# A state-space scan kernel: softplus by its own table, inverse roots by ScalarE, and more exchanged states

## What was changed

1. dt: before, ScalarE took |x| and relu(x) of each projected half, then exp(-|x|) and ln(1+.) over both, and GpSimd added relu and logarithm. Now ScalarE copies the first half out of PSUM with its bias and applies the Softplus function to each half, from a table set of its own, at slot 5 (9 in the first step). dtx is one product of 1024 columns on GpSimd in slot 11 (12 in the first step) instead of two of 512.
2. The inverse roots of the norms: before, ScalarE added eps and GpSimd took the power -0.5. Now ScalarE computes exp(-0.5 ln(v + eps)).
3. More exchanged states: four instead of three in `EXCHANGED_EARLY` and `EXCHANGED_POST`, five instead of four in `EXCHANGED` and `EXCHANGED_ALONE`, four instead of two in `EXCHANGED_POST_ALONE` (the last eight steps).
4. In the first step the two first loads of rows of B and C are issued by SyncE, not by ScalarE. Waits follow these changes.

```diff
--- before.py
+++ after.py
@@ -91,11 +91,12 @@
 PAIRS = STATES // 2
 
 
-EXCHANGED_EARLY = ((2, 15), (8, 4), (11, 8))
-EXCHANGED = ((4, 0), (6, 3), (8, 5), (11, 8))
-EXCHANGED_POST = ((4, 0), (6, 2), (9, 5))
-EXCHANGED_ALONE = ((4, 0), (6, 3), (8, 5), (11, 8))
-EXCHANGED_POST_ALONE = ((7, 3), (10, 7))
+EXCHANGED_EARLY = ((2, 15), (8, 4), (10, 6), (13, 9))
+EXCHANGED = ((4, 0), (6, 2), (8, 5), (11, 7), (13, 9))
+EXCHANGED_POST = ((4, 0), (6, 2), (9, 5), (12, 8))
+EXCHANGED_ALONE = ((4, 0), (6, 2), (8, 5), (11, 7), (13, 9))
+EXCHANGED_POST_ALONE = ((4, 0), (6, 2), (9, 5), (12, 8))
+DTX_SLOT, FIRST_DTX_SLOT = 11, 12
 
@@ -103,6 +104,7 @@
 DW_CUTS = ((0, 3), (3, 6), (6, 9))
 LN_EXP_SET = "natural_log_exp_and_others"
 SILU_SET = "silu_and_others"
+SOFTPLUS_SET = "softplus"
 
 
 class Step:
@@ -284,7 +286,6 @@
         out_w = sb("out_w", [P, HALVES, INNER])
         fc2_w = sb("fc2_w", [P, HALVES, DIM])
         fc2_b = sb("fc2_b", [P, 1])
-        minus_half = sb("minus_half", [P, BLOCKS])
         eps = sb("eps", [P, 1])
         sums = [sb(f"sums{i}", [P, BLOCKS]) for i in range(2)]
         squares = [sb(f"squares{i}", [P, BLOCKS]) for i in range(2)]
@@ -299,8 +300,7 @@
         dt = [sb(f"dt{i}", [P, HALVES, WIN]) for i in range(2)]
         dtx = sb("dtx", [P, HALVES, WIN])
         low_rows = sb("low_rows", [LOW, WIN])
-        dt_lin = sb("dt_lin", [P, HALVES, WIN])
-        dt_exp = sb("dt_exp", [P, HALVES, WIN])
+        dt_lin = sb("dt_lin", [P, WIN])
         skip = sb("skip", [P, HALVES, WIN])
 
         decay = sb("decay", [P, RING, HALVES, WIN])
@@ -345,7 +345,7 @@
 
 
 
-        gate_w, gate_b = dt_lin, dt_exp
+        gate_w, gate_b = xi[0], skip
         x_end = hidden[:, :, :].rearrange("p a n -> p (a n)")
         o_end = yt
         o_t_end = dt[0]
@@ -410,10 +410,7 @@
         s_low = sem("low_ranks_ready")
         s_lowr = sem("low_rows_copied")
         s_dtp = sem("dt_projected")
-        s_lin = sem("dt_positive_part_ready")
-        s_abs = sem("dt_abs_ready")
-        s_e = sem("dt_exp_ready")
-        s_ln = sem("dt_log_ready")
+        s_lin = sem("dt_first_half_copied")
         s_dt = sem("dt_ready")
         s_dtx = sem("dtx_ready")
         s_fill = sem("dtx_in_psum")
@@ -479,7 +476,7 @@
             (fc2_b_in, d["fc2_b"]),
         ]
 
-        SETUP_DVE = 7
+        SETUP_DVE = 6
 
         block = ctx.enter_context(nc.Block())
 
@@ -531,10 +528,10 @@
                 src = xi_dram[b, :, :, win * WIN:(win + 1) * WIN]
                 wait(sp, s_skip, skips)
                 wait(sp, s_xi_st, 16 * (b * PRES + 2 * win + 2))
-                wait(sp, s_dtx, HALVES * (s1 - 1))
+                wait(sp, s_dtx, s1 - 1)
                 wait(sp, s_low, s1)
                 if s1 % WINS == 0:
-                    wait(sp, s_lin, HALVES * s1)
+                    wait(sp, s_dt, HALVES * s1)
                     load_directions_weights(k)
                 sp.dma_start(xi[s1 % 2][:, :, :], src).then_inc(s_xi_in, 16)
 
@@ -584,6 +581,10 @@
                 at = 2 * (m % C_PAIRS)
                 src = bc_dram[s1 % 2:s1 % 2 + 1, 2 * m:2 * m + 2, :, :].broadcast_to((P, 2, 2, WIN))
                 sp.dma_start(bc_rows[:, at:at + 2, :, :], src).then_inc(s_bc[m % C_PAIRS], 16)
+
+            sp.wait_ge(s_setup_dve, SETUP_DVE)
+            for m in (0, 1):
+                load_bc(0, m)
 
             def step(st):
 
@@ -686,7 +687,7 @@
 
                     pe.wait_ge(s_lowr, s1 + 1)
                 else:
-                    pe.wait_ge(s_lin, 2 * s1 + 1)
+                    pe.wait_ge(s_lin, s1)
                 mm(pre_bank[:, :], dt_w[:, a * P:(a + 1) * P], low_rows[0:RANK, :],
                    start=True, stop=True).then_inc(s_dtp, 1)
 
@@ -816,7 +817,7 @@
             conv_alone(2, z_banks[0])
             pe.wait_ge(s_za, 2)
             conv_alone(3, z_banks[1])
-            pe.wait_ge(s_lin, 2)
+            pe.wait_ge(s_dt, HALVES)
             xi_alone(2, pre_bank)
             z_alone(2, post_bank)
             xi_alone(3, z_banks[0])
@@ -875,7 +876,7 @@
                                 in_proj(post_bank, 0, a, s_xip)
                         if n == (9 if st.first else 7):
 
-                            pe.wait_ge(s_lin, 2 * (s + 1) + 2)
+                            pe.wait_ge(s_dt, HALVES * (s + 2))
                             for a in range(HALVES):
                                 in_proj(pre_bank, INNER, a, s_zp)
 
@@ -1059,7 +1060,7 @@
                 elif q // 2 >= 2:
                     wait(act, s_xi_st, 16 * q)
                     wait(act, s_low, q // 2 - 1)
-                    wait(act, s_dtx, HALVES * (q // 2 - 1))
+                    wait(act, s_dtx, q // 2 - 1)
                 silu_in(xi_at(q), bank, 0, s_xia)
 
             def silu_z(q, bank):
@@ -1088,37 +1089,23 @@
                     rows = slice(RANK + c * STATES, RANK + (c + 1) * STATES)
                     nc.scalar.dma_start(bc_dram[par, :, c, :], low_rows[rows, :]).then_inc(s_bcst, 16)
 
-            def load_bc(s1, par, m):
-
-
-                act.wait_ge(s_bcst, 32 * (s1 + 1))
-                wait(act, s_hc, s1 * STATES + 2 * m + 2 - C_RING)
-                at = 2 * (m % C_PAIRS)
-                src = bc_dram[par:par + 1, 2 * m:2 * m + 2, :, :].broadcast_to((P, 2, 2, WIN))
-                nc.scalar.dma_start(bc_rows[:, at:at + 2, :, :], src).then_inc(s_bc[m % C_PAIRS], 16)
-
             def fill_dtx(s1, a):
 
-                act.wait_ge(s_dtx, HALVES * s1 + a + 1)
+                act.wait_ge(s_dtx, s1 + 1)
                 wait(act, (s_u0, s_u1)[a], plain_before(s1 * STATES))
                 nc.scalar.copy(dtx_bank[a][:, :], dtx[:, a, :]).then_inc(s_fill, 1)
 
-            def dt_linear(s1, a, bank=pre_bank):
-
-                act.wait_ge(s_dtp, 2 * s1 + a + 1)
-                if a == 0:
-
-                    wait(act, s_dt, HALVES * s1)
-                run(dt_exp[:, a, :], bank[:, :], ACT.Abs, bias=dt_b[:, a:a + 1]).then_inc(s_abs, 1)
-                run(dt_lin[:, a, :], bank[:, :], ACT.Relu, bias=dt_b[:, a:a + 1]).then_inc(s_lin, 1)
-
-            def dt_softplus(s1):
-
-
-                act.wait_ge(s_abs, 2 * s1 + 2)
-                run(dt_exp[:, :, :], dt_exp[:, :, :], ACT.Exp, scale=-1.0).then_inc(s_e, 1)
-                act.wait_ge(s_e, s1 + 1)
-                run(dt_exp[:, :, :], dt_exp[:, :, :], ACT.Ln, bias=1.0).then_inc(s_ln, 1)
+            def copy_first_half(s1):
+
+                act.wait_ge(s_dtp, 2 * s1 + 1)
+                run(dt_lin[:, :], pre_bank[:, :], ACT.Identity, bias=dt_b[:, 0:1]).then_inc(s_lin, 1)
+
+            def softplus_halves(s1):
+
+                act.wait_ge(s_lin, s1)
+                run(dt[s1 % 2][:, 0, :], dt_lin[:, :], ACT.Softplus).then_inc(s_dt, 1)
+                act.wait_ge(s_dtp, 2 * s1 + 2)
+                run(dt[s1 % 2][:, 1, :], pre_bank[:, :], ACT.Softplus, bias=dt_b[:, 1:2]).then_inc(s_dt, 1)
 
             def decays(s, n):
 
@@ -1194,6 +1181,13 @@
                     wait(act, s_fc2, p)
                 nc.scalar.copy(o_t[:, a, :], bank[:, :]).then_inc(s_ot, 1)
 
+            def inverse_root(i, p, variance, scale):
+
+                run(var_eps[i][:, :], variance, ACT.Ln, bias=eps[:, 0:1], scale=scale).then_inc(s_ve[i], 1)
+                act.wait_ge(s_ve[i], p + 1)
+                wait(act, s_norm[i], p)
+                run(rstd[i][:, :], var_eps[i][:, :], ACT.Exp, scale=-0.5).then_inc(s_rstd[i], 1)
+
             def sum_squares(i, buf, p):
 
 
@@ -1206,14 +1200,14 @@
                                accum_out=squares[i][:, j:j + 1])
                 last.then_inc(s_sq[i], 1)
                 act.wait_ge(s_sq[i], p + 1 - by_vector_until(i, p))
-                run(var_eps[i][:, :], squares[i][:, :], ACT.Identity, bias=eps[:, 0:1], scale=1.0 / INNER).then_inc(s_ve[i], 1)
+                inverse_root(i, p, squares[i][:, :], 1.0 / INNER)
 
             def moments_out(i, p):
 
                 act.wait_ge(s_mom[i], BLOCKS * (by_vector_until(i, p) + 1))
                 wait(act, s_shift[i], p)
-                run(var_eps[i][:, :], moments[i][:, :, 1], ACT.Identity, bias=eps[:, 0:1]).then_inc(s_ve[i], 1)
                 run(negated[i][:, :], moments[i][:, :, 0], ACT.Copy, scale=-1.0).then_inc(s_neg[i], 1)
+                inverse_root(i, p, moments[i][:, :, 1], 1.0)
 
             def normalize(i, buf, p):
 
@@ -1232,16 +1226,15 @@
             copy_low(0, 0)
             silu_z(1, z_banks[1])
             act.wait_ge(s_setup_dve, SETUP_DVE)
+            nc.scalar.preload_act_table_set(SOFTPLUS_SET)
             for a in range(HALVES):
-                dt_linear(0, a, (pre_bank, post_bank)[a])
-            load_bc(0, 0, 0)
-            load_bc(0, 0, 1)
+                act.wait_ge(s_dtp, a + 1)
+                run(dt[0][:, a, :], (pre_bank, post_bank)[a][:, :], ACT.Softplus, bias=dt_b[:, a:a + 1]).then_inc(s_dt, 1)
             nc.scalar.preload_act_table_set(LN_EXP_SET)
-            dt_softplus(0)
+            decays(0, 0)
```

(77 more changed lines are left out.)

## The computation

```python
h = silu(dwconv3x3(conv1x1(x, fc1_w, fc1_b)))            # 256 channels
xi, z = split(conv1x1(h, in_proj_w, in_proj_b)); xi = silu(xi)
# for each of the two directions k (tokens forward, tokens backward):
dt, B, C = split(x_proj_w[k] @ xi, [16, 32])             # ranks 16, states 16 and 16
dt = softplus(dt_proj_w[k] @ dt + dt_proj_b[k])          # 256 channels
def step(hs, inp):                                       # for each of the 16 states
    hs = hs * exp(dt_t * A) + (dt_t * x_t) * B_t
    y_t = sum over states of hs * C_t
y = ys[:, 0] + ys[:, 1, :, ::-1] + Ds * xs               # both directions
y = layernorm(y, out_norm_w, out_norm_b) * silu(z)
y = layernorm(conv1x1(y, out_proj_w, out_proj_b), norm_w, norm_b)
return conv1x1(y, fc2_w, fc2_b) + x                      # 128 channels
```

## The kernel as it stood

| | |
|---|---|
| time, median of 3 runs | 1824.24 us (1821.03 to 1825.96) |
| profiled execution, slowest core | span 1825.1 us (cores: 1815.3 to 1825.1 us) |
| VectorE (DVE) busy | 1726.8 us, 95% |
| GpSimd (POOL) busy | 1634.5 us, 90% |
| TensorE (PE) busy | 1420.6 us, 78% |
| ScalarE (ACT) busy | 1350.2 us, 74% |
| hc = h*C_n on GpSimd | 512 x 2363 ns = 1202.2 us |
| scans on VectorE | 1006 of 1203 to 1277 ns |
| u on VectorE | 836 x 694 ns = 536.6 us |

### Its profile

The page is one execution under the profiler, slowest core; times in us unless marked ns, Lnnn a source line. Parts: engine busy times, 40 slices in busy tenths (PEclk is TensorE's granted clock), DMA queues, the critical chain, the costliest instruction groups (busy, mean ns, idle before and its releaser), DMA issues.

```text
span 1825.1 us, 22876 instructions; the slowest of 8 cores (1815.3 to 1825.1 us)
## 1 busy us (share of the span) xinstructions
PE 1420.6 (78%) x7034; PEld 1078.3 (59%) x7034; DVE 1726.8 (95%) x1971; ACT 1350.2 (74%) x2513; POOL 1634.5 (90%) x824
## 2 busy tenths in 40 slices
PE   7899988987787788888878877776667677767767
PEld 5687766766565556666556655554445455555556
DVE  1779999999999999999998999999999999999996
ACT  2677888878667888888988776765555677788776
POOL 0388999999999999999999999999999899999995
PEclk9788899998889999998998887786556677777788
DMA  3564555565455555567556555564545555555551
GB/s 97 155 205 167 177 191 178 195 198 196 174 194 202 185 171 189 194 202 192 184 176 211 178 192 198 171 200 166 178 166 177 186 189 166 178 195 183 182 187 51
DMA packets 102253, 327.46 MB, mean 179 GB/s; under 512 B 35798, under 2 KB 53344, under 8 KB 69364
## 3 DMA queue, kind: packets, MB, share of 16 engines
q1 hardware_dynamic: 99124, 321.66, 53.5%
q10 hardware_dynamic: 3008, 4.36, 0.8%
HBM read 302.92 MB, written 23.07 MB: 179 GB/s over the span
## 4 chain that ended last, share of the span: by engine, by line
POOL 32%; issue 27%; DVE 23%; PE 9%; ACT 7%; DMA 2%; DVEq 0%; POOLq 0%; SPq 0%; ACTq 0%
POOL hc L1620 21%; DVE h L1465 16%; DVE u_bank L1458 6%; POOL decay L1607 4%; PE y_bank L646 3%; POOL dt L1592 3%; POOL dtx L1602 2%; ACT decay L1130 2%; PE post_bank L656 2%; ACT gated L1205 1%; ACT u_bank L1150 1%; PE pre_bank L690 1%; DMA h<-in_dw_rep 1%; POOL rstd L1574 1%; DMA bc_rows<-bc_scratch 1%
## 5 line engine op out<-in xcount | busy, mean ns | idle before, releaser
L1620 POOL TENSOR_TENSOR hc<-h,bc_rows 128x1024 f32<-128x1024 f32 x512 | 1202.2, 2363 | 149.2 <-DVE h L1465 120.0
L1465 DVE TENSOR_TENSOR_SCAN h<-decay,carry,u_bank 128x512 f32<-128x512 f32 x726 | 891.6, 1277 | 0.2 <-ACT carry L1144 0.2
L646 PE MATMUL y_bank<-ident,hc 128*128 128x128 f32 x4096 | 659.5, 316 | 277.3 <-POOL hc L1620 241.8
L646 PEld LDWEIGHTS y_bank<-ident,hc 128*128 128x128 f32 x4096 | 552.5, 163 | 450.0 <-POOL hc L1620 346.7
L1130 ACT ACTIVATE decay<-dt,A 128x512 f32<-128x512 f32 x836 | 553.7, 715 | 108.8 <-DVE h L1465 107.4
L1458 DVE TENSOR_TENSOR u_bank<-dtx_bank,bc_rows 128x512 f32<-128x512 f32 x836 | 536.6, 694 | 5.2 <-DMA bc_rows<-bc_scratch 4.2
L1607 POOL TENSOR_TENSOR decay<-dtx,bc_rows 128x1024 f32<-128x1024 f32 x94 | 222.5, 2367 | 10.1 <-DMA bc_rows<-bc_scratch 10.1
L1465 DVE TENSOR_TENSOR_SCAN h<-u_bank,carry,decay 128x512 f32<-128x512 f32 x170 | 208.2, 1272 | 14.8 <-issue 12.8
L1150 ACT ACTIVATE u_bank<-dt,A 128x512 f32<-128x512 f32 x188 | 128.6, 688 | 100.0 <-DVE h L1465 99.6
L656 PE MATMUL post_bank<-x_halo,conv_w 128*128 128x256 f32 x504 | 134.5, 418 | 14.2 <-ACT xi L1044 11.2
L1465 DVE TENSOR_TENSOR_SCAN h<-decay,u_bank 128x512 f32<-128x512 f32 x110 | 127.7, 1203 | 11.8 <-ACT carry L1144 11.8
(11 more groups left out here) (188 smaller groups left out, 1488.0 us busy)
## 6 DMA issues: line engine op xcount, KB each, us to landing
bc_rows<-bc_scratch SPq DMA_DIRECT2D x254, 1024.0 KB, 5.4
xi<-xi_scratch SPq DMA_DIRECT2D x24, 512.0 KB, 7.4
z_in<-z_scratch SPq DMA_DIRECT2D x16, 512.0 KB, 6.1
z_scratch<-z_out SPq DMA_DIRECT2D x29, 256.0 KB, 6.8
xi_scratch<-xi SPq DMA_DIRECT2D x16, 256.0 KB, 6.7
xi_scratch<-xi_out SPq DMA_DIRECT2D x16, 256.0 KB, 6.8
x_in<-in_x SPq DMA_DIRECT2D x15, 256.0 KB, 6.8
out<-result SPq DMA_DIRECT2D x15, 256.0 KB, 2.8
```

Source lines behind the costliest of these rows:

```text
L646: return mm(out, in_, ident[:, :], is_transpose=True, start=start, stop=True, skip_group_check=True)
L1465: V.tensor_tensor_scan(h[:, n % RING, a, way], rows[0], rows[1], 0.0 if st.fresh else carry[:, n, a:a + 1], ALU.mult, ALU.add).then_inc(do ...
L1620: G.tensor_tensor(hc[:, n % RING, :, :], h[:, n % RING, :, :], bc_rows[:, n % C_RING, 1, :].rearrange("p (a n) -> p a n", a=1).broadcast_t ...
```

## Timing with the edit

The edit cost 1.6% of the run time.

The changed kernel takes 1854.65 us (1847.12 to 1863.83, 4 runs) against 1825.1 us before (median of 4 runs): the ratio is 1.016, 95% interval 1.012 to 1.0201, slower by some 29 us where 38 us less were forecast.

The account below looks back on a forecast made before the run. The prediction took VectorE to bound the kernel almost throughout, GpSimd close behind. Gains by stage made 49 us, less a quarter for waits about 38 us, giving 1786 us, range 1768 to 1806 us.

Parts of the forecast that it names:

- Each exchanged state more takes 1.18 us from VectorE, 46 us in all: Over the 32 steps, 39 more exchanged states (94 become 133) relieve VectorE of 46 us of products.
- relief expected by stage: Gain per step: last eight some 2.3 us, eight first-image epilogue steps up to 2.4, six early 1.2, nine others half a microsecond.
- GpSimd gains 92 us and loses 116 us, 24 us less in all: GpSimd gains 92 us of products, loses 79 us dt sums, some 6 us dtx and 31 us powers.
- half a microsecond of gain: Nine other steps, with VectorE and GpSimd already near 51.8 us, gain half a microsecond each.
- ScalarE's work stays level, one or two loads against an Exp, a Ln and a pass: Per step ScalarE gets one or two 1.28 us table loads, loses an Exp, a Ln and one of four projection passes.
- A quarter of the 49 us, 12 us, is enough for waits between engines: A quarter off the 49 us gain, allowed for waits between two evenly loaded engines, leaves about 38 us.
- The rival: ScalarE late for the just-in-time decays, 1.5 us for each of 39 states, 1836 us: ScalarE's burst at slot 5 or 11 delays new decays; 46 us relief becomes 12 us loss; chance of slower 0.06.

## Review

### Why the prediction was wrong

**The main cause of the loss.** The forecast was 38 us less; the kernel became some 29 us slower. ScalarE can write the decays of an exchanged state only just in time, since the PSUM bank comes free when the scan before it is done. The change put more such states, and a longer burst of ScalarE's work, close behind one another, so that VectorE stood waiting for ScalarE. VectorE had 43 us less work in the steps and 70 us more idle time, 66 of its 95 us of idle time directly before exchanged scans, all but 3 of these ending with ScalarE's write, and 13 us before the statistics of the second norm. With every instruction kept and only three places changed (state 11 exchanged in place of 10 in steps 1 to 6, state 9 in place of 8 in steps 7 and 16 to 23, and the Softplus work behind the copy of the output projection) the kernel took 1808.91 us, 0.992 of the kernel before (0.9893 to 0.9947), where the full change took 1854.65 us, 1.016 (1.012 to 1.0201). The same work in other places is worth 46 us (42 us in the steps of the two cores compared).

**Step by step.**

- *Each exchanged state more takes 1.18 us from VectorE, 46 us in all.* Right: 78 products fewer, 43 us less busy in the steps. In steps 21 to 23 VectorE's own work fell from 52.0 to 50.8 us a step, but 2.0 to 2.5 us of wait before state 8 made the step 53.0 us long. Of the relief expected by stage, only the steps with few waits gave it: 1.7 us in steps 8 and 9 and 1.6 us in steps 24 and 25; the six early steps grew by 1.4 us and the last six by 1.3 us.
- *GpSimd gains 92 us and loses 116 us, 24 us less in all.* Right by the groups of its instructions (its busy time fell by 19 us): products 222.5 to 314.2 us, sums of dt (79.2 us) and powers (30.6 us) gone, dtx 79.1 to 73.2 us. But it did not decide: with the power put back on GpSimd the kernel took 1861.0 us (ratio 1.0181, 1.0126 to 1.0237), and steps 21 to 23, where the prediction took both engines to stand near 51.8 us and forecast half a microsecond of gain, ran in 50.7 us, 1.4 us less than before, once the waits for ScalarE were gone. GpSimd took 50.9 to 51.2 us for each of them then, less than forecast, but it is close to the limit itself there.
- *ScalarE's work stays level, one or two loads against an Exp, a Ln and a pass.* True as a sum (1350.2 to 1347.2 us) and the step that failed, since the sum was read as the cost. The old work was spread over slots 3, 4 and 5; the new one puts 3.8 us in a row into slot 5 where 2.1 us stood, between the exchanged states 6 and 8. What had been 0.2 us of wait there became 2.1 us: 1.7 us more work ahead, 1.9 us more wait. With Relu in the place of Softplus and the loads left out, all else in place, the kernel took 1812.11 us (0.9921, 0.9887 to 0.9954): the loads cost 43 us of time for 74 us of ScalarE's. With the exchanged states of the kernel before and all loads it took 1845.22 us (1.0079, 1.0034 to 1.0125). The Trainium skill, "ScalarE: Activation LUTs", section "What ACT_TABLE_LOAD costs", states about 1283 ns for a load and a drain of about 1380 ns besides, 2.66 us for a switch. This trace agrees with the first figure (1283 ns for each of the 62 loads around the Softplus) and not with the second: the instruction ahead of one of them ends at 1293.57 us, the load starts at 1293.59 us and the Softplus at 1294.88 us, 1.29 us in all.
- *A quarter of the 49 us, 12 us, is enough for waits between engines.* The term that was mis-sized: the new idle time was 70 us. (A quarter off 49 us leaves 37, not 38.) It had no row behind it, and the prediction looked at two engines where three take part.
- *The rival: ScalarE late for the just-in-time decays, 1.5 us for each of 39 states, 1836 us.* This is the mechanism that happened, and it was given too small a chance. Its size came out near: waits before exchanged scans rose by 51 us, 1.3 us for each of the 39, and the rest of the new idle time stands elsewhere, 13 us of it before the statistics. Its place was broader: some 15 us stand before state 8 in steps 7 and 18 to 23, which was exchanged before as well, and in steps 1 to 6 the burst is ScalarE's unit for xi and z in slot 7. The trace of the kernel before had the sign at state 8: 0.2 us of wait in steps 18 to 22, ended by ScalarE's write. There an exchanged scan already had nothing to spare, and what was put ahead of it on ScalarE showed in full. It had waits before state 6 too, 0.6 to 1.9 us in steps 8 to 15 and ended in the same way, and there the change helped: with the two passes over the projection gone that ScalarE made in slot 4 they vanished, and with dt made the old way they came back in the same steps.

**What is not only the loads.** In steps 1 to 6 the wait of 2.45 us before state 10 is the same with the root back on GpSimd, with dt made the old way and with no loads for Softplus (54.4 us a step in all of them). It went when state 10 was not exchanged: 53.0 us a step with the exchanged states of the kernel before, 51.9 us with state 11 in place of 10. There ScalarE's unit for xi and z stands ahead, and so do the decays of states 11 and 12, which its program writes before those of state 10. So this loss lies in the choice of the exchanged state, not in the Softplus or the root.

**Left open.** In the last six steps waits before states 9 and 12 stay (55.4 us a step in the change, 56.1 us after the three moves, 54.1 us before). The one before state 9, 1.7 us, hangs on the Softplus work and its loads: it is gone with Relu and no loads, and it grows to between 1.9 and 2.9 us when that work stands behind the copy. The one before state 12, 1.4 us, is the same in all of these and 2.3 us with the root on GpSimd; that it comes from the squares and the norm ahead of it is argued from the order of the work, not tried. With dt made the old way and the new exchanged states (1862.38 us) GpSimd is busy 1692.6 us, and how much of that loss is its own was not separated. The new exchanged states alone, on the kernel before, were not run.

### What to carry to other kernels

Sum the work of a third engine by place, not in total: for each operation that can be made only just in time, add up what its engine has in program order between the moment that its buffer comes free and the moment that it is due, and compare that with the time that the consumer leaves. An engine that is busy 74% of the time can hold up one that is busy 95% if its bursts stand right before such operations. Small waits that recur at one place in the trace (0.2 us, step after step) say that the slack there is used up, and what is put ahead of them costs its full length, as here 1.7 us of work cost 1.9 us of wait; moving the burst or the just-in-time operation by one slot can be worth more than taking work away.

### What the runs showed of the hardware

A table load costs ScalarE 1.28 us and hides where nothing due soon stands behind it: steps 21 to 23 take 50.7 us with no load around the dt work, and also 50.7 us with both loads and state 9 exchanged in place of 8; with the loads and state 8 they take 53.0 us. In the last six steps they did not hide: 54.5 us without them, 55.4 us and, with the Softplus work behind the copy, 56.1 us with them. In the trace of the changed kernel the next instruction of ScalarE starts 1.29 to 1.30 us after the start of the load for 167 of 177 loads, with no further pause. A Softplus of 128x512 takes 0.63 us from SBUF and 0.67 us from PSUM with a bias, no longer than the Exp of the decays (0.69 us), so in this kernel the cost lies in its table set and not in the function.
